# Expert stage: the next chunk's projection, norm, turn, logits and gate placed between the products of this chunk

## The edit

For chunk `c + 1`, the first half of the projection is issued behind the products of tile 0 of chunk `c`, the second half behind tile 1, the turn behind tile 2, and the logits behind the third of the eight pairs of tile 3. The additions, the norm, and the gate in two parts (`gate_a`, `gate_b`) are placed to match on VectorE. The turn of q and k of chunk `c - 1` comes behind the first half-projection of chunk `c`. `xT`, `rw` and `mixed` have two buffers each, used in turn. The loops over chunks are written out. At the start of the stage the loads come in the order of need, and each is waited for where it is used.

```diff
-        xT = s.sb("xT", [128, KD, CH])
-        logit, gated, active, shifted, expd, rw = (s.sb(n, [128, TPC, NE]) for n in ("logit", "gated", "active", "shifted", "expd", "rw"))
+        xT = s.sb("xT", [128, 2, KD, CH])
+        rw = s.sb("rw", [128, 2, TPC, NE])
+        logit, gated, active, shifted, expd = (s.sb(n, [128, TPC, NE]) for n in ("logit", "gated", "active", "shifted", "expd"))
...
-        mixed = s.sb("mixed", [128, TPC, QKV])
+        mixed = s.sb("mixed", [128, 2, TPC, QKV])
...
+                sp.dma_start(sim[:], a["sim"].rearrange("(k p) n -> p k n", p=128)).then_inc(sim_in, 16)
                 sp.dma_start(yT[:], yT_view[:, :, 0:CH]).then_inc(y_in, 16)
+                sp.dma_start(w_out[:], a["W_out"].rearrange("(m p) n -> p m n", p=128)).then_inc(w_in, 16)
                 sp.dma_start(xr[:], xr_view[:, 0:TPC, :]).then_inc(y_in, 16)
-
-                def stores(c, more):
-                    sp.wait_ge(x1_ready, (c + 1) * TPC)
-                    sp.dma_start(x1_view[:, ds(c * TPC, TPC), :], x1[:]).then_inc(x1_out, 16)
-                    if more:
-                        sp.dma_start(yT[:], yT_view[:, :, ds((c + 1) * CH, CH)]).then_inc(y_in, 16)
-                        sp.dma_start(xr[:], xr_view[:, ds((c + 1) * TPC, TPC), :]).then_inc(y_in, 16)
-                    sp.wait_ge(rw_ready, c + 1)
-                    sp.dma_start(rw_view[:, ds(c * TPC, TPC), :], rw[:]).then_inc(rw_out, 16)
-
-
-                def qkv_stores(c):
-                    sp.wait_ge(mix_ready, (c + 1) * TPC)
-                    sp.dma_start(v_view[:, ds(c * TPC, TPC), :], mixed[:, :, 2 * HD:QKV]).then_inc(v_out, 16)
-                    sp.wait_ge(qk_ready, c + 1)
-                    sp.dma_start(a["qkT"][:, ds(c * CH, CH)], qkT[:]).then_inc(qk_out, 16)
-
-                stores(0, True)
-                with sp.Fori(1, NCH - 1) as c:
-                    sp.wait_ge(x1_ready, (c + 1) * TPC)
-                    sp.dma_start(x1_view[:, ds(c * TPC, TPC), :], x1[:]).then_inc(x1_out, 16)
-                    sp.dma_start(yT[:], yT_view[:, :, ds((c + 1) * CH, CH)]).then_inc(y_in, 16)
-                    sp.dma_start(xr[:], xr_view[:, ds((c + 1) * TPC, TPC), :]).then_inc(y_in, 16)
-                    qkv_stores(c - 1)
-                    sp.wait_ge(rw_ready, c + 1)
-                    sp.dma_start(rw_view[:, ds(c * TPC, TPC), :], rw[:]).then_inc(rw_out, 16)
-                c = NCH - 1
-                sp.wait_ge(x1_ready, (c + 1) * TPC)
-                sp.dma_start(x1_view[:, ds(c * TPC, TPC), :], x1[:]).then_inc(x1_out, 16)
-                qkv_stores(c - 1)
-                sp.wait_ge(rw_ready, c + 1)
-                sp.dma_start(rw_view[:, ds(c * TPC, TPC), :], rw[:]).then_inc(rw_out, 16)
-                qkv_stores(c)
-                for sem in (x1_out, rw_out, v_out, qk_out):
+                sp.dma_start(ident[:], a["ident"]).then_inc(ident_in, 16)
+                sp.dma_start(gate_sig[:], a["gates"].broadcast_to([128, NE])).then_inc(aux_in, 16)
+                sp.dma_start(expert_no[:], a["expert_no"]).then_inc(aux_in, 16)
+                for k in range(KD):
+                    sp.dma_start(w_qkv[:, k, :], a["w_qkv"][k * 128:(k + 1) * 128, :]).then_inc(qkv_in, 16)
+                store_x1(0)
+                load_y(1)
+                store_rw(0)
+                for c in range(NCH):
+                    if c:
+                        store_qk(c - 1)
+                    if c + 1 < NCH:
+                        store_x1(c + 1)
+                    if c + 2 < NCH:
+                        load_y(c + 2)
+                    store_v(c)
+                    if c + 1 < NCH:
+                        store_rw(c + 1)
+                store_qk(NCH - 1)
...
+                def add_x(c, j0):
+
+                    if j0 == 0:
+                        dve.wait_ge(y_in, (c + 1) * 32)
+                        at_least(dve, x1_out, c * 16)
+                    for j in (j0, j0 + 1):
                         dve.wait_ge(x1_psum, c * TPC + j + 1)
...
+                def normalize(c):
+                    dve.wait_ge(rstd_ready, c + 1)
+                    at_least(dve, xT_psum, c)
+                    at_least(dve, norm_ready, c * TPC)
...
+                def gate_a(c):
+
+                    ch = Chain(dve, gate_step, c * GATE)
                     dve.wait_ge(lg_psum, c + 1)
                     dve.wait_ge(inv_ready, c + 1)
+                    if c == 0:
+                        dve.wait_ge(sig_ready, 1)
+                    at_least(dve, rw_ready, c)
...
                     nc.vector.tensor_tensor(shifted[:], gated[:], gmax[:, :].unsqueeze(2).broadcast_to([128, TPC, NE]), ALU.subtract).then_inc(shift_ready, 1)
+                    assert ch.n == GATE_A
+
+                def gate_b(c):
+                    ch = Chain(dve, gate_step, c * GATE + GATE_A)
+                    ch.wait()
...
+                    at_least(dve, rw_out[c % 2], c // 2 * 16)
+                    nc.vector.tensor_tensor(rw[:, c % 2, :, :], expd[:], total[:, :].unsqueeze(2).broadcast_to([128, TPC, NE]), ALU.mult).then_inc(rw_ready, 1)
+                    assert GATE_A + ch.n == GATE, ch.n
+
+                def mix(c, j, e0, e1):
+
+                    first = (c * TPC + j) * NE
+                    if j == 0 and e0 == 0:
+                        dve.wait_ge(rw_ready, c + 1)
+                    for e in range(e0, e1):
                         bank = (j * PAIRS + e // 2) % NP
                         src = pP[:, bank, (e % 2) * QKV:(e % 2 + 1) * QKV]
                         dst = acc[:, j, e % 2, :]
                         if e % 2 == 0:
                             dve.wait_ge(p_psum, c * BANKS + j * PAIRS + e // 2 + 1)
                         if e < 2:
-                            ins = nc.vector.tensor_scalar(dst, src, rw[:, j, e:e + 1], None, ALU.mult)
+                            at_least(dve, mix_ready, (c - 1) * TPC + j + 1)
+                            nc.vector.tensor_scalar(dst, src, rw[:, c % 2, j, e:e + 1], None, ALU.mult).then_inc(acc_step, 1)
                         else:
-                            dve.wait_ge(dve_sem, ch.base + e - 1)
-                            ins = nc.vector.scalar_tensor_tensor(dst, src, rw[:, j, e:e + 1], dst, ALU.mult, ALU.add)
-                        ch.mark(ins)
-                    ch.wait()
-                    if j == 0:
-                        dve.wait_ge(qk_psum, c)
-                        dve.wait_ge(v_out, c * 16)
-                    nc.vector.tensor_tensor(mixed[:, j, :], acc[:, j, 0, :], acc[:, j, 1, :], ALU.add).then_inc(mix_ready, 1)
-
-                dve.wait_ge(w_loaded, 16 * NW)
+                            dve.wait_ge(acc_step, first + e - 1)
+                            nc.vector.scalar_tensor_tensor(dst, src, rw[:, c % 2, j, e:e + 1], dst, ALU.mult, ALU.add).then_inc(acc_step, 1)
+                    if e1 == NE:
+                        dve.wait_ge(acc_step, first + NE)
+                        if j == 0:
+                            at_least(dve, qk_psum, c - 1)
+                            at_least(dve, v_out[c % 2], c // 2 * 16)
+                        nc.vector.tensor_tensor(mixed[:, c % 2, j, :], acc[:, j, 0, :], acc[:, j, 1, :], ALU.add).then_inc(mix_ready, 1)
...
+                add_x(0, 0)
                 dve.wait_ge(pow_sim, 1)
                 for k in range(KD):
-                    ins = nc.vector.tensor_tensor(sim[:, k, :], sim[:, k, :], sim_inv[:], ALU.mult)
-                    ins.then_inc(sim_ready, 1)
-                head(0, 0)
+                    nc.vector.tensor_tensor(sim[:, k, :], sim[:, k, :], sim_inv[:], ALU.mult).then_inc(sim_ready, 1)
+                add_x(0, 2)
+                statistics(0)
+                normalize(0)
                 clamp(0)
-                dve.wait_ge(sig_ready, 1)
-                PER = GATE + MIX + HEAD
-                with dve.Fori(0, NCH - 1) as c:
-                    base = HEAD + c * PER
-                    gate(c, base)
-                    mix(c, 0, base + GATE)
-                    mix(c, 1, base + GATE)
-                    head(c + 1, base + GATE + 2 * PAIRS * 2)
-                    mix(c, 2, base + GATE + HEAD)
-                    clamp(c + 1)
-                    mix(c, 3, base + GATE + HEAD)
-                c, base = NCH - 1, HEAD + (NCH - 1) * PER
-                gate(c, base)
-                for j in range(TPC):
-                    mix(c, j, base + GATE)
+                dve.wait_ge(aux_in, 32)
+                gate_a(0)
+                gate_b(0)
+                for c in range(NCH):
+                    more = c + 1 < NCH
+                    mix(c, 0, 0, NE)
+                    if more:
+                        add_x(c + 1, 0)
+                    mix(c, 1, 0, NE)
+                    if more:
+                        add_x(c + 1, 2)
+                        statistics(c + 1)
+                    mix(c, 2, 0, 4)
+                    if more:
+                        normalize(c + 1)
```

(208 more changed lines are left out.)

62 lines of the change are left out of this document (20 added, 42 removed).

## The program it belongs to

```python
# end of the state-space block
x = x + (residual + y @ W_out)
# the experts, cut before their causal attention
h = _layernorm(x)
logits = _normalize(h, -1) @ _normalize(sim_matrix, 0) - sigmoid(gates)
gated = relu(logits)
inactive = sum(gated > 0, axis=1) == 0          # no expert above zero:
mask = where(inactive & is_one_of_top_2(logits), 1.0, gated > 0)
rw = softmax(where(mask > 0, gated, -inf))      # 16 experts
q = einsum('bte,bted->btd', rw, einsum('btc,ecd->bted', h, q_proj))
k = einsum('bte,bted->btd', rw, einsum('btc,ecd->bted', h, k_proj))
v = einsum('bte,bted->btd', rw, einsum('btc,ecd->bted', h, v_proj))
```

## Where the time went without the edit

| what | value |
|---|---|
| time, median of 3 runs (lowest to highest) | 3829.44 us (3829.14 to 3837.76) |
| the profiled execution, its own time / its span | 3835.25 us / 3833.4 us |
| busy over the span: PE, DVE, ACT, POOL | 87%, 73%, 59%, 25% |
| the expert stage, first load issued to last copy of q and k | 919.41 to about 1449 us |
| 1082 to 1144 us (62 us, about one chunk): PE, DVE, ACT busy | 55.63, 34.55, 5.26 us |
| granted TensorE clock in that stretch | 0.94 of full speed |

### Its profile

The page is one execution under the profiler, slowest core; times in us unless marked ns, Lnnn a source line. Parts: engine busy times, 40 slices in busy tenths (PEclk is TensorE's granted clock), DMA queues, the critical chain, the costliest instruction groups (busy, mean ns, idle before and its releaser), DMA issues. The chain is left out here.

```text
span 3833.4 us, 57106 instructions
## 1 busy us (share of the span) xinstructions
PE 3345.7 (87%) x18410; PEld 1691.7 (44%) x18410; DVE 2789.3 (73%) x4210; ACT 2244.8 (59%) x3984; POOL 955.0 (25%) x906
## 2 busy tenths in 40 slices
PE   7849999886989897988769999999999999996896
PEld 3327777674555555767322222222222222223664
DVE  6639999995555563544568888888888888844665
ACT  5759999995010101212116888888888888882342
POOL 7539999993000000000220000000000000001100
PEclk9969999998999998999878999999999999997998
DMA  3448333402010102020330010000001000001101
GB/s 127 167 143 191 101 99 100 120 25 89 27 52 27 52 11 57 12 63 12 110 86 7 13 25 20 15 20 14 21 13 25 14 21 13 13 4 59 33 22 44
DMA packets 187734, 197.94 MB, mean 52 GB/s; under 512 B 66962, under 2 KB 134162, under 8 KB 186708
## 3 DMA queue, kind: packets, MB, share of 16 engines
q1 hardware_dynamic: 187492, 194.79, 17.9%
HBM read 127.38 MB, written 67.37 MB: 51 GB/s over the span
## 5 line engine op out<-in xcount | busy, mean ns | idle before, releaser
L1677 DVE TENSOR_REDUCE attn_part_max<-attn_pM 128x1 f32<-128x1024 f32 x1024 | 1204.9, 1219 | 161.4 <-PE attn_pM L1732 158.1
L1657 ACT ACTIVATE attn_probs<-attn_pE 128x512 f32<-128x512 f32 x2048 | 1089.7, 597 | 204.9 <-PE attn_pE L1781 201.0
L1781 PE MATMUL attn_pE<-attn_q,attn_k_exp 128*128 128x512 bf16 x2048 | 628.6, 385 | 31.0 <-ACT attn_q L1629 24.7
L535 POOL TENSOR_TENSOR scan_dbu<-scan_du,scan_b_all 128x2048 f32<-128x2048 f32 x128 | 578.3, 4554 | 16.9 <-DVE scan_h L594 15.0
L1752 PE MATMUL attn_pA<-attn_probs,attn_v 128*32 128x512 f32 x4096 | 560.3, 604 | 0.0
L594 DVE TENSOR_TENSOR_SCAN scan_h<-scan_abar,scan_states,scan_dbu 128x512 f32<-128x512 f32 x384 | 458.9, 1282 | 0.5 <-ACT scan_abar L559 0.5
L1781 PEld LDWEIGHTS attn_pE<-attn_q,attn_k_exp 128*128 128x128 bf16 x2048 | 139.3, 97 | 607.3 <-ACT attn_probs L1657 456.7
L559 ACT ACTIVATE scan_abar<-scan_delta,scan_decay 128x512 f32<-128x512 f32 x512 | 377.5, 738 | 16.4 <-DVE scan_h L594 16.3
L608 PE MATMUL scan_hT<-scan_ident,scan_h 128*128 128x128 f32 x2048 | 323.8, 282 | 69.8 <-ACT scan_hcT L546 28.1
L546 ACT ACTIVATE scan_hcT<-scan_hT,scan_c_t 128x512 f32<-128x512 f32 x512 | 372.5, 728 | 2.2 <-PE scan_hT L608 2.0
L946 PE MATMUL moe_pP<-moe_w_qkv,moe_xT 128*128 128x384 f32 x1024 | 355.1, 508 | 10.6 <-DVE moe_acc L836 10.6
(11 more groups left out here) (274 smaller groups left out, 3870.8 us busy)
## 6 DMA issues: line engine op xcount, KB each, us to landing
scan_b_all<-mid_BC SPq DMA_DIRECT2D x32, 1024.0 KB, 10.0
attn_q<-mid_q_parts SPq DMA_DIRECT2D x224, 64.0 KB, 2.4
mid_gT<-front_gT SPq DMA_DIRECT2D x8, 1024.0 KB, 8.0
mid_uT<-front_uT SPq DMA_DIRECT2D x8, 1024.0 KB, 9.4
mid_dT<-front_dT SPq DMA_DIRECT2D x8, 1024.0 KB, 4.3
scan_delta<-mid_dT SPq DMA_DIRECT2D x8, 1024.0 KB, 7.5
scan_u_in<-mid_uT SPq DMA_DIRECT2D x8, 1024.0 KB, 9.8
scan_g<-mid_gT SPq DMA_DIRECT2D x8, 1024.0 KB, 5.4
```

What stands on the lines that cost most here:

```text
L535: nc.gpsimd.tensor_tensor(dbu[:, G % NDBU, :, :], du[:, u % 2, :, :], b_row, ALU.mult).then_inc(dbu_ready, 1)
L1657: nc.scalar.activation(probs[:, kt % 4, h, :], pE[:, bank(item), :], ACT.Exp, scale=SCALE).then_inc(exp_done, 1)
L1677: nc.vector.reduce_max(part_max[:, h, j, i:i + 1], pM[:, m % 2, :], AXIS_X).then_inc(max_read, 1)
L1781: nc.tensor.matmul(pE[:, bank(item), :], k_exp[:, par, kt * 128:(kt + 1) * 128], q[:, qc, h, :], start=True, stop=True).then_inc(e_psum, 1)
```

## Timing with the edit

Run time went down by 2.4%.

The changed kernel takes 3741.33 us, median of 4 runs (3737.72 to 3746.78), against 3833.6 us for the kernel before (4 runs, 3829.14 to 3839.49): a ratio of 0.976, 95% interval 0.9737 to 0.9782, so about 92 us or 2.4% less. The profiled execution took 3746.78 us with a span of 3745.0 us, 88.4 us less than the span before.

The account below looks back on a forecast made before the run. The prediction took TensorE to bound the expert stage. It took 8.8 us for a chunk at seven boundaries, 62 us, and some 9 us at the start, together 71 us: 3758 us, range 3744 to 3774.

Parts of the forecast that it names:

- What bounds the stage: Expert stage: TensorE bounds it; VectorE is busy 34.55 of 62 us and mostly idles waiting for a product.
- Which waits go: Chunk's end and projection: TensorE's waits there, about 6.3 us, and stalls of 2.4 us fall away, save 0.6 us.
- The range: Whole kernel: 3744 to 3774 us around a forecast of 3758 us.
- the term for a chunk: Each chunk of the expert stage: 8.8 us saved, at seven boundaries 62 us.
- The border: Chunk's end, turn of q and k through logits and four banks: about 6.3 of 15.44 us lost.
- the clock: Logits after the idle stretch ran at the lower clock; a busier engine may win another 1 us.
- the gate that stays: Before the next chunk's first bank: gate_b still precedes it, leaving 0.6 us of stall.
- The stalls: Inside the projection and behind the norm: 0.85 + 1.51 = 2.4 us, said to fall away.
- The sum: Each chunk: border loss, stalls and clock, less the remaining gate stall, taken as 8.8 us.
- How the border was read: Chunk's end: TensorE turns q and k, waits for xT, computes logits, fills four banks, then waits for the gate.
- The start: Stage start: engines waited for w_qkv; with its 3 MB loaded last, the projection begins some 9 us earlier.
- The way to the other side: VectorE's fixed order around tile 3 costs TensorE some 10 us a chunk, code fetched late: about 3842 us; slower 0.01.

## Afterwards

### Why the prediction was right in its mechanism and too small in its size

**Main cause.** At every border between chunks TensorE had idled for the turn of q and k and for the copy of `xT`, and had then run logits and first products at the lower clock. With two `xT` buffers and the next chunk's work between this chunk's products it idles 0.24 us in a step instead of 6.7 and holds the full clock. The mean step went from 63.19 to 51.79 us. Putting back only the border (one `xT`, turn, logits and gate at the chunk's end) raised the step to 58.02 us, the stage by 43.8 of the 88.9 us that the whole change takes off it, and the time from 3741.33 to 3791.39 us, 50 of the 92 us.

**What bounds the stage: right.** The prediction took TensorE as the bound and VectorE's idle time as waits for products. In a step after, TensorE is busy 51.56 of 51.79 us and VectorE 34.72.

**Which waits go: right.** The prediction named the turn, the copy of `xT`, the gate, and the stalls within the projection and behind the norm. All are gone but 0.24 us for the gate. With projection and norm put back in one piece the step was 54.44 us, 2.65 more.

**The range: wrong, and the failed step is the size of the term for a chunk.** The prediction was 3758 us with 3744 as its low end; 3741.33 lies below. It took 8.8 us a step, 62 us for seven borders; a mean step gave 11.40, and behind its first product the stage gave 77.2. These 15 us and 2.7 of the start are the 18 us by which the stage's gain, 88.9 us, exceeds the 71 that were forecast. Of the 2.6 us that a step gave above 8.8, the four parts below show 2.3; the rest stays open.

- *One step stood for all.* The prediction read a step of 62.55 us. The six whole steps of that execution run from 62.55 to 63.86 us, mean 63.19: 0.6 us that the one step did not show. They differ in how long TensorE stays at half clock behind the border, 7.1 us there and 9.5 us one chunk earlier.
- *The border* was put at 6.3 us lost, plus 1 for the clock, less 0.6 for the gate that stays: 6.7. By the start times of the weight loads, tile 3 with the border and the next four banks took 1096.41 - 1070.37 = 26.04 us in that step before. After, it took 1112.20 - 1094.43 = 17.77, and 18.31 with the turn of q and k, which now comes later: 7.7 less. The logits went from 3.38 to 1.85 us, 1.5 where the prediction had allowed 1 for the clock, and the gate holds TensorE for 0.24 us, not 0.6.

```profile
1070.37 9.98 PEld L946 LDWEIGHTS moe_pP<-moe_w_qkv,moe_xT 128*128 128x128 f32 x32
...
1112.20 2.88 PEld L993 LDWEIGHTS moe_pP<-moe_w_qkv,moe_xT 128*128 128x128 f32 x10 [0.85 <-DVE moe_acc L872]
```

- *The stalls* within the projection and behind the norm were put at 0.85 + 1.51 = 2.4 us, the idle times of the matmul rows, whose ends are modelled. Taken from start to start they were 1.0 + 1.8 = 2.8.
- *The sum* of the parts was 9.1 and was written down as 8.8.

*How the border was read* was partly wrong too. The prediction had TensorE wait for the gate after four banks. In the kernel before, the weight loads at that place show an idle time of only 0.30 us: the first products ran at a granted clock of 0.51 and took up the time of the gate. A real wait for the gate shows where the clock is held: with logits and gate at the end of the chunk, but two `xT` buffers, TensorE idles 1.41 us there at a granted clock of 1.00, and the step is 52.96 us.

**The start: right in cause, too small in size.** 9 us were forecast, and the first product came 11.7 us earlier after the first load (43.47 to 31.76). The projection alone starts 9.8 us earlier; the rest is, for the greater part, a table load of 1.28 us ahead of the first copy of `xT`, which now runs behind it. With the old start put back the first product came at 41.96 us.

**The table load: not seen.** The prediction counted the 3.25 us wait for `xT` without asking what it held. 1.28 us of it was ScalarE loading its activation table in each pass of its loop. The kernel before with only that loop written out had a mean step of 60.90 us, 2.29 less: the idle time became 1.5 us shorter, and TensorE's busy time 0.8. Of written-out loops the prediction had named only the risk; one of them alone won this part. The Trainium skill, "ScalarE: Activation LUTs", section "What ACT_TABLE_LOAD costs", gives about 1283 ns for the load and about 1380 ns more for a drain, for a switch to a different set. The trace agrees on the load, with 1283 ns in all seven, and shows no such drain: the copy of `xT` starts 1.91 us behind the copy of q and k with the load between them and 0.49 us behind it without, a difference of 1.42 us.

**The way to the other side** was VectorE's fixed order, with the gate amid tile 3 and late fetching of written-out code, at 3842 us. Neither showed: the logits' 1.85 us and the gate's first part leave no idle time on TensorE, and its only wait in the stage's steps is the 0.24 us.

**The account.** The stage's length, from its first load to its last store of q and k, in one profiled execution of each kernel:

| kernel | stage, us | less than the row above |
|---|---|---|
| before | 529.8 | |
| before, ScalarE's loop written out | 513.9 | 15.9 |
| changed, but the border as before | 484.7 | 29.2 |
| changed, but logits and gate at the chunk's end | 449.4 | 35.3 |
| changed | 440.9 | 8.5 |

So the double `xT`, with the turn of q and k in the next chunk, is worth 35.3 us, logits and gate amid tile 3 are worth 8.5, and the table load with what follows from it 15.9. The 29.2 are the next chunk's projection and norm in pieces and the new start of the stage: put back alone in the changed kernel, they cost 17.9 and 10.5 us. That leaves 0.8 us for all else in that row, the other engines' written-out loops included. Turn and double `xT` were not separated.

### What to carry to other kernels

When an engine that bounds a stage idles at each border of a loop, take the loss from start to start of like instructions, and look at the granted clock behind the idle stretch: part of the loss sits in work that looks busy. Read several passes of the loop before pricing one: here they differed by 1.3 us. Hold the operand that crosses the border twice, and put the next pass's short dependent chains between this pass's long products, a few products apart, so that each link has time to finish. Look inside the longest wait for what the other engine did in it: here, over a third was a table load that the loop had brought in.

### What the runs showed of the hardware

- The clock fell after less idling than the kernel before had. With the border put back but no table load, TensorE idled 1.23 and 1.67 us around a turn of 0.66 us; the logits behind it had a mean granted clock of 0.71, and the next stretch of 5.40 us ran at 0.50, its 1.2 GHz level; idling of 1.41 us in one piece, with products on either side, left the step at 1.00. The Trainium skill, "TensorE: Matmul & The Clock Gate", Part 1, says that the gate halves the clock of an idle engine and that activity releases it. The traces agree, with 0.51 and 1.00 before and behind the release.
- The same idling does not cost the same time in every pass. Behind waits of 1.3 and 3.25 us around the turn, the half clock lasted 7.1 us in one step of the kernel before and 9.5 us in the step ahead of it, and the steps were 62.55 and 63.86 us long.
- Half clock and a wait on another engine overlap. In the step with the border put back the first products ran at half clock and no wait for the gate followed; with the clock held the same gate gave 1.41 us of idling. The two are therefore not to be added up.
